# Two transformer blocks on 8 cores: second layer in two row chunks, dense context products, table loads by one-number steps, reciprocals stored from where they are made

**Trace summary.** How to read it: one execution, slowest core, us unless ns; L and a number is a source line. 1 busy time by engine, 2 the same in 40 slices (tenths; PEclk the granted TensorE clock), 3 DMA queues, 4 the chain that set the end, 5 groups by cost and what they waited for, 6 DMA issues and landing times.

```text
span 318.0 us, 6215 instructions; the slowest of 8 cores (312.0 to 318.0 us)
## 1 busy us (share of the span) xinstructions
PE 285.8 (90%) x2068; PEld 222.9 (70%) x2068; DVE 202.4 (64%) x526; ACT 185.8 (58%) x452; POOL 84.0 (26%) x99
## 2 busy tenths in 40 slices
PE   8586899999989999999999968998989999995566
PEld 8564697666668577656788958987666766875456
DVE  2799735967774759674267998447657566345552
ACT  1325346998887798789511333428798968610322
POOL 2067644986982322520023101000000000000000
PEclk9989559999999999999999997979999999999789
DMA  6991111111012100010020035000000001100000
GB/s 145 315 269 44 34 40 45 33 53 34 20 45 58 50 18 21 29 55 19 27 77 2 0 73 161 2 23 10 2 8 28 17 20 29 22 19 0 2 0 16
DMA packets 10238, 14.81 MB, mean 47 GB/s; under 512 B 1632, under 2 KB 6368, under 8 KB 10208
## 3 DMA queue, kind: packets, MB, share of 16 engines
q1 hardware_dynamic: 9344, 13.10, 14.4%
q10 hardware_dynamic: 864, 1.32, 1.8%
HBM read 14.24 MB, written 0.18 MB: 45 GB/s over the span
## 4 chain that ended last, share of the span: by engine, by line
PE 70%; DVE 17%; issue 5%; POOL 3%; ACT 3%; DMA 1%; DVEq 0%; SPq 0%; ACTq 0%; POOLq 0%
PE pj_bank L964 12%; PE s_pair L954 12%; PE pj_bank L987 12%; PE pj_bank L814 5%; PE pj_bank L822 4%; PE pj_bank L999 4%; PE pj_bank L815 3%; PE pj_bank L816 3%; PE pj_bank L850 3%; PE pj_bank L1056 2%; PE s_pair L1025 2%; PE s_pair L1026 2%; PE pj_bank L880 1%; ACT probs L1223 1%; PE pj_bank L830 1%
## 5 line engine op out<-in xcount | busy, mean ns | idle before, releaser
L1223 ACT ACTIVATE probs<-s_pair,negmax 128x512 f32<-128x512 f32 x96 | 65.7, 688 | 12.0 <-DVE negmax L1446 10.9
L1446 DVE TENSOR_REDUCE negmax<-s_pair 128x2 f32<-128x1024 f32 x48 | 58.5, 1220 | 21.9 <-PE s_pair L954 21.6
L1233 ACT COPY pT<-pj_bank 128x512 f32<-128x512 f32 x88 | 48.9, 587 | 11.0 <-PE pj_bank L964 10.5
L964 PE MATMUL pj_bank<-ident,probs 128*128 128x128 f32 x384 | 52.9, 278 | 1.6 <-ACT probs L1223 1.4
L964 PEld LDWEIGHTS pj_bank<-ident,probs 128*128 128x128 f32 x384 | 42.3, 141 | 11.6 <-issue 7.7
L987 PE MATMUL pj_bank<-pT,v_sb 128*64 128x256 f32 x384 | 46.5, 385 | 0.0
L987 PEld LDWEIGHTS pj_bank<-pT,v_sb 128*64 128x64 f32 x384 | 25.5, 136 | 16.4 <-issue 4.1
L760 POOL TENSOR_TENSOR x_own<-x_own,bias_rows 128x256 f32<-128x256 f32 x2 | 1.4, 724 | 97.3 <-DVE h_f L1411 97.3
L954 PE MATMUL s_pair<-k_hi,q_hi 64*128 64x512 f32 x96 | 24.5, 506 | 0.1
L822 PE MATMUL pj_bank<-ident 128*128 128x128 f32 x140 | 23.2, 331 | 1.5 <-POOL ident L743 1.5
L1473 DVE TENSOR_TENSOR oT<-pj_bank,r_sb 128x256 f32<-128x256 f32 x24 | 10.2, 423 | 21.5 <-PE pj_bank L987 15.3
(11 more groups left out here) (188 smaller groups left out, 605.7 us busy)
## 6 DMA issues: line engine op xcount, KB each, us to landing
r_sb<-r_s SPq DMA_DIRECT2D x48, 64.0 KB, 2.6
stage<-w SPq DMA_DIRECT2D x11, 256.0 KB, 2.7
raw<-w ACTq DMA_DIRECT2D x5, 256.0 KB, 11.4
raw<-w SPq DMA_DIRECT2D x3, 384.0 KB, 11.8
wo<-wo SPq DMA_DIRECT2D x2, 512.0 KB, 8.7
rope_cs<-tables SPq DMA_DIRECT2D x1, 544.0 KB, 11.6
raw<-w SPq DMA_DIRECT2D x2, 256.0 KB, 10.2
raw<-w SPq DMA_DIRECT2D x1, 512.0 KB, 13.9
```

The source lines that it names most:

```text
L964: ins = pe.transpose(pj("t", u, head, kk)[:, at_col:at_col + P], probs[:, u % 2, t, head, kt * P:(kt + 1) * P], ident[:, :])
L1223: act.activation(probs[:, u % 2, t, head, :], scores("sm", u, t)[:, head, :], ACT.Exp, bias=negmax[:, u % 2, t, head:head + 1], accum_out= ...
L1233: act.copy(pT[:, u % 2, head, 2 * kk:2 * kk + 2, :], pj("t", u, head, kk).rearrange("p (k q) -> p k q", q=W)).then_inc(S["pt_act"], 1)
L1446: dve.tensor_reduce(negmax[:, u % 2, t, :], scores("sm", u, t)[:, :, :], AX_X, ALU.max, negate=True).then_inc(S["max_made"], 1)
```

**Starting point.**

| what | before |
|---|---|
| time, median of 3 runs | 324.94 us (321.0 to 352.88) |
| the profiled execution | 319.78 us, span 318.0 us on the slowest core |
| TensorE (PE) busy | 285.8 us, 90% of the span |
| VectorE (DVE) busy | 202.4 us, 64% |
| ScalarE (ACT) busy | 185.8 us, 58% |
| GpSimd (POOL) busy | 84.0 us, 26% |
| share of the chain that ended last | PE 70%, DVE 17%, issue 5%, POOL 3%, ACT 3%, DMA 1% |

**Reference program.**

```python
# L0, with c = cond, ctx = ctx_768 (32 rows of 96): 16 heads of 64, rotary places on q and k
x = attn(adaln(x, c), adaln(x, c)) @ wo + x          # self attention, 512 keys
x = attn(adaln(x, c), ln(ctx))     @ wo + x          # cross attention, 32 keys
x = gelu(adaln2(x, c) @ w1 + b1) @ w2 + b2 + x
# L1: no rotary places, context not normalised
x = attn(h1, h1) @ o1 + x                            # h = norm(x) * (1 + scale) + shift
x = attn(h2, ctx) @ o2 + x
a, g = split(h3 @ W1 + b1); x = (a * gelu(g)) @ W2 + b2 + x
```

**Patch.**

- `OUT_PARTS`, `TILES_OF`, `CHUNKS_OF`: layer 1 works in two chunks of 128 rows, each through attention and tail; queries of both are projected together. Units of layer 1 are 16, each with one tile of queries, one bank of four turns for each head, and weighted-sum products of 128 columns. The output projection splits its heads 7 and 1 (before 6 and 2).
- Layer 0's cross scores take the keys as the standing operand, 64 by 32 in a quadrant of output partitions, and the queries as 256 moving columns; the result lies key by query and is copied (`cst`) and turned (`ct`). Context keys and values, folded keys and values are made in quadrants, copied and turned. Layer 1's query weight arrives already turned, as does its context.
- Reciprocals are stored to DRAM from the partitions on which they are made, 4 bytes an element; only units 15 and 31, each layer's last, are spread by TensorE and a copy instead.
- `Exp` and `Gelu` tables of ScalarE are called for by activations of one number at places of the table (`gl`, `xl`).
- Root steps run tile by tile with one-column operands, two operations a step in place of three.
- All pT copies are ScalarE's; two of the weights' low halves are made on GpSimd; `WARMS` goes from 35 to 27. `STARTS` is written anew.

```diff
 OWN = N * BATCH // CORES
 GT = 2
 W = GT * P
-CHUNKS_OF = (N // W, OWN // W)
+TILES_OF = (GT, 1)
+CHUNKS_OF = (N // W, OWN // P)
 UNITS = PAIRS * sum(CHUNKS_OF)
-OUT_PARTS = ((0, 6), (6, 8))
+OUT_PARTS = ((0, 7), (7, 8))
 SCALE = float(DH) ** -0.5
 EPS = 1e-5
-CHAIN = 12
+CHAIN = 10
 SINE_POOL = (0, 2, 4, 6)
 PJ_SLOTS = 4
 STAGES = 2
+SPREAD_BY_PE = (2 * PAIRS - 1, 4 * PAIRS - 1)
 CQ_RING = 4
 WARM_PRODUCTS = 2
...
-def root_newton(dve, half_var, sq, y, step, n):
-    dve.wait_ge(step, n)
-    dve.tensor_tensor(sq, y, y, ALU.mult).then_inc(step, 1)
-    dve.wait_ge(step, n + 1)
-    dve.tensor_tensor(sq, sq, half_var, ALU.mult).then_inc(step, 1)
-    dve.wait_ge(step, n + 2)
-    dve.scalar_tensor_tensor(out=y, in0=sq, scalar=1.5, in1=y, op0=ALU.add, op1=ALU.mult).then_inc(step, 1)
-TURNED_BY_VECTOR = (
-    (0, 16, ()),
-    (16, 24, ((0, 1),)),
-)
-TURNED_DVE = {(u, h, kk) for first, end, parts in TURNED_BY_VECTOR for u in range(first, end) for h, kk in parts}
-WARMS = 35
+def root_newton(dve, half_var, sq, y, step, before, n):
+    k = y.shape[1]
+    for t in range(k):
+        col = slice(t, t + 1)
+        dve.wait_ge(step, before[t])
+        dve.tensor_scalar(sq[:, col], y[:, col], y[:, col], half_var[:, col], ALU.mult, ALU.mult).then_inc(step, 1)
+    for t in range(k):
+        col = slice(t, t + 1)
+        dve.wait_ge(step, n + t + 1)
+        dve.tensor_scalar(y[:, col], sq[:, col], 1.5, y[:, col], ALU.add, ALU.mult).then_inc(step, 1)
...
             def from_context(kind, li):
                 claim(kind, li)
                 pe.wait_ge(kv_in, 16 * 2 * (li + 1))
-                pe.wait_ge(S["ctxT_made"], at("ctxT_made", "ctxc", li))
+                if li:
+                    pe.wait_ge(ctxT_in, 16)
+                else:
+                    pe.wait_ge(S["ctxT_made"], at("ctxT_made", "ctxc", li))
                 w = (ck if kind == "kt" else cv)[li]
-                for j in range(PAIRS):
-                    ins = pe.matmul(pj(kind, li)[:, j * J:(j + 1) * J], w[0:CD, j * P:(j + 1) * P], ctxT[:, :],
+                for a in range(P // J):
+                    ins = pe.matmul(pj(kind, li)[quadrant(a), 0:W], ctxT[:, li, :], w[0:CD, a * W:(a + 1) * W],
                                     start=True, stop=True)
                 ins.then_inc(S["pj_full"], 1)
-            def turn_query_weight(i):
-                claim("wqt", i)
-                pe.wait_ge(cqw_in, 16)
-                for j in range(4):
-                    ins = pe.transpose(pj("wqt", i)[:, j * P:(j + 1) * P], wq_raw[:, 4 * i + j, :], ident[:, :])
+            def turn_from_context(kind, li):
+                claim(kind, li)
+                if kind == "ktt":
+                    pe.wait_ge(S["k_rows_kept"], at("k_rows_kept", "ktr", li))
+                else:
+                    pe.wait_ge(S["v_rows_kept"], at("v_rows_kept", "vtr", li))
+                rows = rows_from_context(li, kind == "vtt")
+                for b in range(2):
+                    ins = pe.transpose(pj(kind, li)[:, b * P:(b + 1) * P], rows[:, b * P:(b + 1) * P], ident[:, :])
                 ins.then_inc(S["pj_full"], 1)
             def fold_values(li, e):
...
                 claim("vw", li, e)
                 pe.wait_ge(co_in, 16 * (li + 1))
                 pe.wait_ge(S["vT_made"], at("vT_made", "vtc", li))
-                for h in range(e, H, 2):
-                    j = h % (P // J)
-                    ins = pe.matmul(pj("vw", li, e)[j * J:(j + 1) * J, h // 4 * D:(h // 4 + 1) * D], vcT[half(e), h // 2, :],
-                                    co[li][half(e), h // 2, :], start=True, stop=True)
+                for p in range(PAIRS):
+                    i = p // (P // J)
+                    ins = pe.matmul(pj("vw", li, e)[quadrant(p % (P // J)), i * D:(i + 1) * D], vcT[half(e), p, :],
+                                    co[li][half(e), p, :], start=True, stop=True)
                 ins.then_inc(S["pj_full"], 1)
             def fold_keys(e):
                 claim("kw", e)
+                pe.wait_ge(cqw_in, 16)
                 pe.wait_ge(S["kT_made"], at("kT_made", "ktc"))
+                for p in range(PAIRS):
+                    i = p // (P // J)
+                    ins = pe.matmul(pj("kw", e)[quadrant(p % (P // J)), i * D:(i + 1) * D], kT[half(e), p, :],
+                                    wqT[half(e), p, :], start=True, stop=True)
+                ins.then_inc(S["pj_full"], 1)
+            def turn_folded_keys(e):
+                claim("kwt", e)
+                pe.wait_ge(S["kw_rows_kept"], at("kw_rows_kept", "kwr", e))
                 for i in range(2):
-                    pe.wait_ge(S["wqT_made"], at("wqT_made", "wqc", i))
-                for p in range(PAIRS):
-                    ins = pe.matmul(pj("kw", e)[:, p * J:(p + 1) * J], wqT[half(e), p, :], kT[half(e), p, :],
-                                    start=True, stop=True)
+                    ins = pe.transpose(pj("kwt", e)[:, i * P:(i + 1) * P], cq_sin[:, 2 + e, i * P:(i + 1) * P], ident[:, :])
                 ins.then_inc(S["pj_full"], 1)
...
             def turn_probs(u, head, kk):
                 claim("t", u, head, kk)
-                pe.wait_ge(S["exp_made"], last("exp_made", [("exp", u, t, head) for t in range(GT)]))
-                for k in range(2):
-                    for t in range(GT):
-                        kt, at_col = 2 * kk + k, k * W + t * P
+                pe.wait_ge(S["exp_made"], last("exp_made", [("exp", u, t, head) for t in tiles(layer(u))]))
+                keys_in = KT // len(turned_parts(u))
+                for k in range(keys_in):
+                    for t in tiles(layer(u)):
+                        kt, at_col = keys_in * kk + k, k * width(layer(u)) + t * P
                         ins = pe.transpose(pj("t", u, head, kk)[:, at_col:at_col + P],
                                            probs[:, u % 2, t, head, kt * P:(kt + 1) * P], ident[:, :])
                 ins.then_inc(S["pj_full"], 1)
             def recip_rows(u):
                 claim("r", u)
-                pe.wait_ge(S["recip_made"], at("recip_made", "recip", u))
-                pe.transpose(pj("r", u)[0:2 * GT, 0:P], recips[:, :], ident[:, :]).then_inc(S["pj_full"], 1)
+                pe.wait_ge(S["r_wide_made"], at("r_wide_made", "recip", u))
+                for t in tiles(layer(u)):
+                    ins = pe.transpose(pj("r", u)[:, t * P:(t + 1) * P], r_wide[:, t, :], ident[:, :])
+                ins.then_inc(S["pj_full"], 1)
...
                 for kt in range(KT):
                     for head in range(2):
-                        turned = (u, head, kt // 2)
-                        if turned in TURNED_DVE:
-                            pe.wait_ge(S["pt_dve"], at("pt_dve", "tl", *turned))
-                        else:
-                            pe.wait_ge(S["pt_act"], at("pt_act", "tc", *turned))
-                        ins = pe.matmul(pj("av", u)[half(head), 0:W], v_sb[:, kt, 2 * p + head, :],
-                                        pT[:, u % 2, head, kt, :], start=(kt == 0), stop=(kt == KT - 1))
+                        pe.wait_ge(S["pt_act"], at("pt_act", "tc", u, head, kt * len(turned_parts(u)) // KT))
+                        ins = pe.matmul(pj("av", u)[half(head), 0:width(li)], v_sb[:, kt, 2 * p + head, :],
+                                        pT[:, u % 2, head, kt, 0:width(li)], start=(kt == 0), stop=(kt == KT - 1))
...
+                    need_high(1, 1, c)
                     _, hi, lo = norm_buffers(1, 1, c)
-                    for t in range(GT):
+                    for t in tiles(li):
                         ts = slice(t * P, t * P + P)
-                        ins = three(out[:, t, :], hi[:, ts], lo[:, ts], kw_hi[:, :], kw_lo[:, :])
+                        ins = three(out[:, t, :], hi[:, ts], lo[:, ts], kw_hi[:, :], kw_lo[:, :], (1, 1, c), True)
                 else:
-                    pe.wait_ge(S["diag_made"], at("diag_made", "diag"))
-                    pe.wait_ge(S["cq_cos"], at("cq_cos", "ra", c, p))
-                    name, *by = sine(c, p)
-                    pe.wait_ge(S[name], at(name, *by))
-                    cs = slice(p * 2 * J, (p + 1) * 2 * J)
-                    for t in range(GT):
-                        ts = slice(t * P, t * P + P)
-                        pe.matmul(out[:, t, cs], cq_cos[:, p % CQ_RING, ts], k_diag[:, p, :], start=True, stop=False)
-                        ins = pe.matmul(out[:, t, cs], cq_sin[:, p % CQ_RING, ts], k_diag_s[:, p, :], start=False,
-                                        stop=True)
+                    pe.wait_ge(S["k_negated"], at("k_negated", "diag"))
+                    pairs = range(2 * p, 2 * p + 2)
+                    for j in pairs:
+                        name, *by = sine(c, j)
+                        pe.wait_ge(S["cq_cos"], at("cq_cos", "ra", c, j))
+                        pe.wait_ge(S[name], at(name, *by))
```

(166 more changed lines are left out.)

509 lines of the change are left out of this document (270 added, 239 removed), and 57 rows, old and new, of the table STARTS.

**Outcome.** The edit cost 107.4% of the run time.

The changed kernel took 669.87 us in the median (666.37 to 673.41, 4 runs). The kernel before, run beside it, had a median of 334.1 us (321.0 to 352.88). The ratio is 2.074, 95% interval 2.045 to 2.103: twice as slow, where 311 us was forecast.

The account below looks back on a forecast made before the run. TensorE was taken as the bound, with a chain of small VectorE and TensorE steps after 283 us. Gains of 4.5, 3, 2.5, 3 and 1 or 2 us, about 14 from 324.94, gave 311 us, between 301 and 321.

Parts of the forecast that it names:

- reciprocal turns: The 24 turns of the reciprocals on TensorE, 0.11 us each, fall away: 2.5 us gained.
- The rival named for the slower side: 128-column products cost like 256-column ones, quadrants run singly, ScalarE limits through pT copies: about 328 us; slower, chance 0.07.
- Dense context products: Layer 0 cross attention: score products in 32-key quadrants gain 4.5 us; context products and folded keys 6, counted as 3.
- 64 products: Padded score products of 0.22 us each, 14 us, taken off TensorE's path; quadrant products of about 7.5 us replace them.
- The second layer in two chunks: Layer 1: half the 35 us tail hidden, about 25 us remain, some 8 us enter a full stage: 1 or 2 gained.
- Root steps and table loads: Root steps without a wait between tiles, and Gelu tables (1.28 us each) loaded ahead: some 3 us gained.

**Why the prediction was wrong.**

**The main cause: the store of single numbers.** The change dropped the turn of the reciprocals by TensorE and stored each 4-byte number from its own partition to its place in DRAM, 512 numbers packed side by side. Such a store landed some 17.2 us after its issue, where the row store of before took 1.2 us, and the division waits for it in every unit but the last of each layer. With that store alone replaced (turned by VectorE, runs of 128 bytes) the changed kernel took 319.18 us in place of 669.87 us; with that store alone put into the old kernel, it took 687.37 us in place of 324.17 us. The count of writes is not the reason: with each number in its own 512 or 64 bytes the same 512 writes landed in 1.9 and 2.1 us, and the kernel took 314.01 and 313.98 us. With 16 bytes for each, four in 64 bytes, they landed in 4.0 us, and the kernel took 349.76 us. So it is the packing of single numbers that costs. The mechanism behind it stays open. That writes into the same 64 bytes of DRAM are completed one after another fits the direction of the series and not its size: three further writes in 64 bytes added 0.9 us to the delay (3.0 against 2.1 us), fifteen added 15.1 us. Nor do neighbours in 64 bytes alone set it: 128 runs of 16 bytes, four in 64 bytes as well, landed in 2.3 us. No trace shows the memory itself.

The Trainium skill, page "DMA: Bandwidth & Descriptors", section "Anatomy of one DMA — SWDGE (gpsimd) path", says of DMAs issued over GpSimd that the semaphore write waits until the data are confirmed in memory, and that this "can cause a surprisingly long delay especially when the write target is HBM". The trace shows the like for a store that SyncE issues: its packets had run 1.2 us after the issue, and its sixteen completion signals came 16 to 21 us after it. The same page of the Trainium skill, section "Specifications", names 512 bytes as the least transfer for full rate, with a read-modify-write below it. That is a rule on rate. If the read-modify-write alone set the landing, 4-byte writes in blocks of their own would be as bad as packed ones; landing in 1.9 us they are not.

**The step that failed.** The forecast counted the reciprocal turns as pure gain ("The 24 reciprocal turns of 0.11 us give 2.5 us") and gave the store that replaced them no price. The diff carried a flag for a slow non-contiguous transfer. What I left unasked was how many pieces the new transfer has (512 against 4), where they lie, and whether anything on the path waits for it: the division does, and through its PSUM bank TensorE. The runs showed, in place of nothing, a landing of 17.2 us where it had been 1.2 us, and some 350 us on the total. The rival named for the slower side (128-column products as dear as 256-column ones, quadrants that do not run side by side, ScalarE as the limit; 328 us) had nothing of it, so the chance of 0.07 for slower was as wrong as the time.

**What the rest of the change did.** In the mended kernel, the changed one with VectorE's turn and stores of 128-byte runs, the ratio to the kernel before was 0.989, interval 0.984 to 0.995: some 3.6 us of 325, where 14 were forecast. The kernels with each number in its own 512 or 64 bytes, which spread wrong numbers by otherwise equal steps, took 314.01 and 313.98 us, beside 324.17 and 325.59 us of the kernel before; what the VectorE turn and its four stores cost in the mended one was not measured apart. By stage, medians of the eight cores in the kernel before and in the mended one (a stage ends where the residual sum of its last chunk starts):

| stage | before | mended | forecast |
|---|---|---|---|
| start to the end of layer 0's self attention | 160.1 us | 158.5 us | part of 2.5 less (reciprocal turns) |
| layer 0's cross attention and feed-forward | 47.7 | 48.8 | 7.5 less |
| layer 1 up to its last self attention | 72.0 | 78.6 | 8 more |
| tail | 33.4 | 28.3 | 10 less |

The stages of the mended kernel add up to no gain over the kernel before (314.2 against 313.2 us), as its profiled execution, 321.37 us, was one of its slower ones. In the kernel with 512-byte blocks (314.01 us) they are 156.5, 49.7, 75.2 and 28.6 us.

*Dense context products, forecast 4.5 and 3 us less.* The products did shrink: in the kernel that stores each number in its own 512 bytes, which has the same products, the context ones took 3.3 us (three groups of 1.1 us) in place of 9.5 us (5.5, 2.1 and 1.9), and the score products, of 32 keys by 256 queries, ran several at a time (behind the bar: busy time of the group in us, mean ns of one):

```profile
L1140 PE MATMUL s_pair<-cq_cos,keys 64*32 64x256 f32 x64 | 5.7, 445 | 1.0 <-DVE cq_sin L1666 0.5 <-issue 0.4
L1140 PE MATMUL s_pair<-cq_sin,keys 64*32 64x256 f32 x64 | 5.6, 440 | 0.0
...
L946 PE MATMUL pj_bank<-rot_q,ctxT 96*32 96x256 f32 x8 | 1.1, 634 | 0.0
L946 PE MATMUL pj_bank<-stage,ctxT 96*32 96x256 f32 x8 | 1.1, 630 | 2.0 <-DMA rot_q<-w 2.0
L946 PE MATMUL pj_bank<-raw,ctxT 96*32 96x256 f32 x16 | 1.1, 385 | 0.0
```

Eight of the score products follow eight others after 0.46 us, from the timeline of the same kernel:

```profile
152.66 0.64 PE L1140 MATMUL s_pair<-cq_cos,keys 64*32 64x256 f32 x8
153.12 0.61 PE L1140 MATMUL s_pair<-cq_sin,keys 64*32 64x256 f32 x8
```

At that pace all 128 take 7.4 us (an estimate), where the forecast had 7.5; the 128 of before went in pairs of 0.22 us, 14 us as forecast (its "64 products" are these pairs). So the price of the products was right, and what it left out is what else the stage waits for. It did not shorten. In the mended kernel the chain that ended last passes through the load of layer 1's context weights into the tile of rotated queries, which is issued only when layer 0's last cross queries have been rotated, and then, on ScalarE, through a table load:

```profile
179.71 6.70 DMA rot_q<-w
186.41 0.24 issue
186.66 1.97 PE pj_bank L950 x16
...
189.09 1.13 ACT L1397
190.22 0.16 issue
190.39 0.64 ACT c_probs L1397
```

In the kernel before, the same load took 6.0 us from 187.0 us on, and nothing is listed as waiting for it; here TensorE and ScalarE, each in its own order, come to work on these weights first. The new steps in a row (copy, turn, copy) add to it; no run took either away, so their shares are not shown. Windows over that stage, first of the kernel before (stretch, time, busy us and records of PE, PEld, DVE, ACT and POOL, granted clock, DMA share, GB/s):

```profile
163.00:185.00 22.00, 21.10 (x182) 20.45 (x181) 19.13 (x55) 5.99 (x13) 5.72 (x8) 1.00 0.06 25
185.00:213.00 28.00, 24.29 (x178) 22.89 (x178) 17.46 (x73) 10.21 (x21) 2.19 (x3) 0.88 0.26 67
```

and of the kernel with 512-byte blocks:

```profile
153.00:178.00 25.00, 21.71 (x216) 13.94 (x209) 18.51 (x55) 7.42 (x16) 6.00 (x8) 0.93 0.04 12
178.00:208.50 30.50, 22.20 (x200) 18.21 (x200) 21.15 (x86) 16.61 (x35) 2.14 (x3) 0.85 0.30 79
```

TensorE is idle for 8.3 us in the second window and was for 3.7, and its granted clock is a little lower in both. In the first it was busy for 21.1 of 22 us before and is for 21.7 of 25 us after.

*The second layer in two chunks.* The attention stage grew by 6.6 us, near the 8 forecast (by 3.2 us in the kernel with 512-byte blocks); the tail gave back 5.1 us and not 10. Halving the rows did not halve its steps. By the chains of the kernel before and of the one with 512-byte blocks, the cross attention's softmax took 4.9 us for two tiles and 3.9 us for one, the feed-forward, from its turned norm to its sum, 7.8 and 8.4 us. A product of 128 columns costs what one of 256 did. The timeline of the kernel with 512-byte blocks, at full clock, has starts 0.11 us apart:

```profile
286.10 0.27 PE L904 MATMUL pj_bank<-h_hi,cq_w_hi 128*128 128x128 f32 x1
286.21 0.28 PE L908 MATMUL pj_bank<-h_hi,cq_w_lo 128*128 128x128 f32 x1
286.32 0.28 PE L913 MATMUL pj_bank<-h_lo,cq_w_hi 128*128 128x128 f32 x1
```

The chain of the kernel before has 0.12 us for each such product of 256 columns at full clock:

```profile
312.14 0.12 PE pj_bank L814
312.26 0.12 PE pj_bank L815
312.37 0.12 PE pj_bank L816
```

This part of the strongest rival was true, and cost far less than the rival's time. In the last chunk of the kernel with 512-byte blocks they took 0.21 us each: TensorE had been busy for half of the time in the ten us from 290 us on, and its granted clock was 0.50, the lower level of 1.2 GHz. The 24 products took 5.5 us there; before, with twice the columns, 3.9 us, as the granted clock was back at 1.00 for more than half of them. The windows of the kernel with 512-byte blocks:

```profile
290.00:300.00 10.00, 4.93 (x33) 4.24 (x31) 5.29 (x16) 3.12 (x6) 0.00 (x0) 0.74 0.03 8
300.00:312.00 12.00, 7.80 (x33) 7.24 (x33) 3.27 (x11) 1.66 (x5) 0.45 (x1) 0.50 0.02 5
```

*Root steps and table loads, forecast 3 us.* Not measured apart. In the chain of the tail a root step took 0.59 us before (286.68 to 287.27 us) and 0.55 us after (298.96 to 299.51 us in the kernel with 512-byte blocks): one operation less, but each of the rest longer (0.28 and 0.23 us, before 0.17). Of table loads there were four before, 1.28 us each, and there are eight now, one of them on the chain shown above.

*A leftover of the new path.* Even mended, the reciprocals arrive later than before: the division waited 14.0 us in all for the spread read, against 6.2 us. It waited as long (14.3 us) with each number in its own 512 bytes. The first line is the mended kernel's, in its list of waits:

```profile
DVE oT L1634 <- DMA r_sb<-r_s: 14.0, 9, 4.3
```

and this the kernel's before:

```profile
DVE oT L1473 <- DMA r_sb<-r_s: 6.2, 4, 2.3
```

**What to carry to other kernels.**

Price a new transfer by its pieces and their neighbours, not by its bytes: 2 KB stored as 512 packed numbers landed in some 17 us, in rows in 1.2 us. Before an operation that puts data in order is taken away as overhead, ask what the next one has to do in its place; a turn of 128 by 32 numbers in 32-by-32 blocks on VectorE costs 0.21 us. And a cut in the busy time of an engine need be no gain where its next work waits for something else, as in the cross attention stage, where it waited for the next layer's weights.

**What the hardware showed unexpectedly.**

- A DMA can look finished in the trace (its last packet 1.2 us after the issue) and yet land only 21 us after the issue. A queue's busy share, 1.3% here, says nothing about such a wait; the time from issue to whoever waits for it does.
- Writes of 4 bytes are not slow as such: 512 of them, 64 or 512 bytes apart, landed in 1.9 to 2.1 us; four in 64 bytes took 4.0 us, sixteen some 17 us. Reads of another tensor slowed along with them, from 2.5 to 4.5 us in layer 1.
- In the changed kernel single stores took now about 10, now about 20 us. On cores 0 and 1 the first stores, issued at 37.93 and 36.20 us of their own spans, had delays of 21.0 and 9.7 us. Cores that store at the same time may hold each other up; this was not tried.
- At full clock products of fp32r halves with 128 columns started 0.11 us apart, those with 256 columns 0.12 us.
